# Own orders for the first and the last step of a fused attention and MoE kernel

### Which function is being tuned?

```python
x = x + attn(layernorm(x))      # x: (2, 1024, 128)
#   q, k, v = split(x @ qkv_w.T); rotary on q and k
#   scores = where(causal, q @ k.T / 8, -inf); softmax(scores) @ v; @ out_w.T
x = x + moe(layernorm(x))
#   probs = softmax(x @ gate_w.T); top 2 of 8 experts for each token
#   keep = counts <= 1.25 * 2048 / 8 ; an expert over that adds nothing
```

### What does the change do?

The two token turns on TensorE move from behind score tile (0,2) to behind (0,0) of the first frame. On VectorE the sine step moves from behind the maxima of (0,3) to behind those of (0,2), and the split of the turned tokens from behind the first maximum of (0,1) to behind the last of (0,0); on ScalarE the copies of the turned tokens move ahead of the exponential of (0,1). For the last step TensorE gets two lists of its own: the Q items leave the step's frame and go into the one after it, behind the transposes and the first output projection; the gate's turns go behind the second output projection.

```diff
-PE_EXTRA = {"first": placed("S02+: XT2 XT3", "Q12: XD0"), "over": placed("P14-: GT0 GT1", "Y1-: GL0 GT2 GL1")}
-ACT_EXTRA = {"first": placed("S011+: XC2 XC3"), "over": placed("P1-: GC0 GC1 GC2")}
-DVE_EXTRA = {"first": placed("S031+: XR1", "S011+: XL2 XL3"), "last": placed("Y11-: GN0"), "over": placed("Y00-: GN1")}
+PE_EXTRA = {"first": placed("S00+: XT2 XT3", "Q12: XD0"), "over": placed("Y1-: GT0 GT1 GL0 GT2 GL1")}
+PE_LAST = [i for i in PE_ORDER if i[0] != "Q" or i[1]]
+PE_OVER = items("T110- T100- T112- T102- T111- Y0- Q13- Q12- P10- P12- P14- Y1-")
+ACT_EXTRA = {"first": placed("S030+: XC2 XC3"), "over": placed("P1-: GC0 GC1 GC2")}
+DVE_EXTRA = {"first": placed("S021+: XR1", "S000+: XL2 XL3"), "last": placed("Y11-: GN0"), "over": placed("Y00-: GN1")}
...
-        def run(eng, order, step, extra):
+        def run(eng, order, step, extra, last=None, over=None):
             assert all(anchor in order for added in extra.values() for anchor in added)
 
-            def frame(p, b, added):
+            def frame(p, b, added, order=order):
...
-            frame(PAIRS - 1, 1, extra.get("last", {}))
-            frame(PAIRS - 1, 2, extra.get("over", {}))
+            frame(PAIRS - 1, 1, extra.get("last", {}), last or order)
+            frame(PAIRS - 1, 2, extra.get("over", {}), over or order)
...
-            run(pe, PE_ORDER, step, PE_EXTRA)
+            run(pe, PE_ORDER, step, PE_EXTRA, PE_LAST, PE_OVER)
```

### What does the profiler show before the change?

The page is one execution under the profiler, slowest core; times in us unless marked ns, Lnnn a source line. Parts: engine busy times, 40 slices in busy tenths (PEclk is TensorE's granted clock), DMA queues, the critical chain, the costliest instruction groups (busy, mean ns, idle before and its releaser), DMA issues.

```text
span 549.7 us, 12621 instructions
## 1 busy us (share of the span) xinstructions
PE 492.5 (90%) x4066; PEld 341.6 (62%) x4066; DVE 426.4 (78%) x1367; ACT 315.6 (57%) x736; POOL 253.4 (46%) x149
## 2 busy tenths in 40 slices
PE   1657799999999999999999999999999999988632
PEld 1324476767766676776676767677666767656522
DVE  5847677878787887969697978787878879695257
ACT  1317483848576666657584838485766666554200
POOL 2701918091817363553628180918173635500435
PEclk9998999999999999999999999999999999999955
DMA  6101716162525344352617171715253443506020
GB/s 184 77 0 40 191 40 169 57 159 55 157 56 162 72 129 96 113 121 79 145 61 169 43 182 42 172 37 159 52 162 72 129 96 104 123 4 141 1 77 0
DMA packets 25928, 53.97 MB, mean 98 GB/s; under 512 B 5936, under 2 KB 13360, under 8 KB 25904
## 3 DMA queue, kind: packets, MB, share of 16 engines
q1 hardware_dynamic: 25040, 52.45, 36.9%
q10 hardware_dynamic: 864, 1.22, 0.6%
HBM read 4.36 MB, written 1.05 MB: 10 GB/s over the span
## 4 chain that ended last, share of the span: by engine, by line
PE 82%; POOL 6%; DVE 6%; issue 4%; ACT 1%; DMA 1%; SPq 0%; POOLq 0%; DVEq 0%; ACTq 0%
PE s_ps L1005 25%; PE ring_ps L1018 14%; PE o_ps L1050 13%; PE o_ps L1032 9%; PE ring_ps L1066 5%; PE ring_ps L987 5%; PE ring_ps L978 3%; PE ring_ps L980 3%; PE ring_ps L979 3%; DVE y L816 1%; POOL qk_r L550 1%; POOL qk L540 1%; POOL qk_swap L540 1%; PE s_ps L933 1%; DVE qk_r L856 1%
## 5 line engine op out<-in xcount | busy, mean ns | idle before, releaser
L638 ACT ACTIVATE p_head<-p_head,neg_max 128x512 f32<-128x512 f32 (+7 forms) x256 | 195.3, 765 | 31.1 <-DVE neg_max L788 31.1
L788 DVE CUSTOM_DVE_ANT_0 p_head<-s_ps,mask 128x512 f32<-128x512 f32 (+7 forms) x256 | 186.6, 754 | 31.6 <-issue 31.5
L540 POOL TENSOR_TENSOR qk<-qk,cos_s 128x1024 f32<-128x1024 f32 x30 | 71.1, 2371 | 222.5 <-DMA qk_swap<-qk 222.5
L1005 PE MATMUL s_ps<-qk_r 64*128 64x512 f32 (+3 forms) x768 | 158.7, 525 | 10.4 <-DVE neg_max L788 8.5
L1005 PEld LDWEIGHTS s_ps<-qk_r 64*128 64x128 f32 x768 | 66.8, 190 | 67.6 <-issue 57.2
L1018 PE MATMUL ring_ps<-ident,p_head 128*128 128x128 f32 x672 | 95.0, 278 | 2.4 <-ACT pt L645 1.2
L1018 PEld LDWEIGHTS ring_ps<-ident,p_head 128*128 128x128 f32 x672 | 75.5, 141 | 24.0 <-issue 11.8
L650 ACT ACTIVATE o_t<-o_ps 128x512 f32<-128x512 f32 x32 | 19.1, 597 | 117.5 <-PE o_ps L1050 117.5
L816 DVE SCALAR_TENSOR_TENSOR y<-ring_ps,inv_sum,y 128x128 f32<-128x128 f32 x256 | 70.4, 344 | 20.0 <-PE ring_ps L1066 18.5
L1050 PE MATMUL o_ps<-pt,v 128*64 128x256 f32 (+3 forms) x640 | 79.5, 395 | 0.7 <-ACT pt L645 0.7
L796 DVE COPY pt<-ring_ps 128x512 f32<-128x512 f32 (+2 forms) x112 | 63.7, 602 | 21.2 <-PE ring_ps L1018 21.1
(11 more groups left out here) (92 smaller groups left out, 384.8 us busy)
## 6 DMA issues: line engine op xcount, KB each, us to landing
regrouped<-by_block SPq DMA_DIRECT2D x256, 120.0 KB, 2.3
qk_swap<-qk SPq DMA_DIRECT2D x64, 256.0 KB, 2.4
y<-in_x SPq DMA_DIRECT2D x4, 256.0 KB, 7.1
w_qk<-in_qkv_wT SPq DMA_DIRECT2D x8, 128.0 KB, 2.2
out_y<-y SPq DMA_DIRECT2D x1, 1024.0 KB, 5.1
cos_s<-in_cos ACTq DMA_DIRECT2D x1, 512.0 KB, 4.4
sin_s<-in_sin ACTq DMA_DIRECT2D x1, 512.0 KB, 5.7
w_v<-in_qkv_wT SPq DMA_DIRECT2D x8, 64.0 KB, 1.9
```

The source lines that it names most:

```text
L540: pool.tensor_tensor(dst[:, hf, :, :], dst[:, hf, :, :], rotary(tab, hf), ALU.mult).then_inc(rope_part, 1)
L638: nc.scalar.activation(rows, rows, ACT.Exp, scale=-1.0, bias=neg_max[:, n:n + 1], accum_out=row_sum[:, b % 2, c, h, j:j + 1]).then_inc(pro ...
L788: nc.vector.tensor_tensor_reduce(probs[c][h][:, p_off(c, j):p_off(c, j) + w], s_bank(c, j, h)[:, 0:w], mask[:, 8 * P - w:8 * P], -1.0, 3.4 ...
L1005: mm = nc.tensor.matmul(s_bank(c, j, h)[:, 512 * hf:512 * hf + width], qk_r[rows, b % 2, c, 0, j * P:(j + 1) * P], qk_r[rows, b % 2, hf, 1 ...
```

### How long did it take before?

| what | value |
|---|---|
| median of three runs | 551.72 us |
| profiled execution, its own time | 551.52 us |
| its span | 549.7 us |
| TensorE matmul busy | 492.5 us (90%) |
| VectorE busy | 426.4 us (78%) |
| ScalarE busy | 315.6 us (57%) |
| GpSimd busy | 253.4 us (46%) |
| share of TensorE in the chain that ended last | 82% |

### Did it help?

Faster: a run takes 1.4% less time than it did.

The time fell from 551.55 to 543.95 us (medians; after: 543.39 to 544.48 in four runs). The ratio is 0.9863, interval 0.9842 to 0.9885: faster by 7.6 us, and the forecast was 544.2. The profiled execution took 544.48 us, the longest of the four, with a span of 542.7 where it had been 549.7.

The account below looks back on a forecast made before the run. TensorE was taken to set the pace in the middle, so time changes only before and after its steady run: 551.7 - 6.0 (start) - 1.5 (end) = 544.2 us, range 541.5 to 547.5.

Parts of the forecast that it names:

- The chain at the start: First frame: the small score product starts near 25.9 us, not 30.70, and large tile (1,3) near 31.7, 6.0 us earlier.
- The forecast's own stages: First frame: small product ends near 27.1 us; two maxima of 0.4, sine step 1.2 plus about 1.2, three maxima about 1.0.
- The steady run should move by the whole 6.0: Behind the large tile: turned tokens ready by about 33 us, before the first projection reading them, so all 6.0 us carry.
- The end: Last step: VectorE's copies end near 510.8 us, not 511.4; the second output ends near 520.0, not 521.6; 1.5 us won.
- the forecast's way to end slower: Idle TensorE before the first output drops its clock, 8.4 us more; half the start's gain lost; about 556 us, chance 0.02.

### Why was the prediction right, and where it was not?

**The main cause is the start.** With the new orders of the first frame alone the kernel took 544.67 us against 552.31, ratio 0.9865 (0.9836 to 0.9894); the whole change measured 0.9863 and, a second time, 0.9862. In the profiled execution the start gave 5.09 of the 7.04 us by which the last write came earlier, and the end 1.95. The steady run hands the start's gain on whole: from the second score tile behind the large one to the second output of the step before the last it took 453.05 to 453.28 us in all eight traces, before and after.

**How near the number came is in part luck.** The forecast was 544.2 us, of which 6.0 at the start and 1.5 at the end; 543.95 was measured. In the profiled execution the start was worth 0.9 less than forecast and the end 0.45 more, and from one execution to another the start alone varied by 2.9.

**The chain at the start: right.** The forecast was that the small score product would no longer wait behind the token turns, that the sine step would come after GpSimd was through, and that the large score tile would start 6.0 us earlier. It started 6.52 us earlier (31.22 for 37.74). The forecast's own stages add up to a start near 31.3, not the 31.7 that it used, which makes up most of the difference. With the sine step put back behind the maxima of (0,3) it started at 34.05: 3.7 us come with the turns and what belongs to them moved, 2.8 more with the sine step moved. Beside GpSimd the sum of that step took 2.80 us and GpSimd's product 2.90; apart they took 1.22 and 1.90. The Trainium skill says of this, in GPSIMD Engine Reference, section Specifications, that GpSimd shares its way to the on-chip memory with VectorE instructions that have two inputs there; the trace agrees, with those four numbers. That the sine step came after GpSimd was through held in two of the profiled executions with this order; in the four others its product began 1.0 to 1.2 us before GpSimd was through and took 2.06 to 2.27 us, not 1.22.

**"The steady run should move by the whole 6.0": wrong as a fixed sum.** The step that failed is the assumption that the work between the large tile and the steady run keeps its pace. In the profiled execution 5.09 us of the 6.52 arrived, because TensorE ran the next score tile (3.36 us for 2.51 before) and the projections at a granted clock of 0.50, which is 1.2 GHz, until almost 44 us. With the same orders at the start, five profiled executions moved the steady run by 5.09, 5.98, 6.67, 6.69 and 7.96 us, while the large score tile started within 0.55 us in all five (30.89 to 31.44). From there to the second score tile behind it they took 9.89 to 13.01 us, and 11.68 before the change; what differs is how long TensorE's work took at either level of the clock. One experiment bears on the cause: TensorE's idle time ahead of the score tile behind the large one was filled with transposes that nobody reads. In its one profiled execution the clock stayed at 1.00 and the tile took 1.77 us, where it took 2.63 to 3.36 in the five without filling, and the run was 2.9 us ahead of the profiled whole change at the last step. But one execution without filling, whose large tile itself ran at the upper level (1.99 us for 3.79), came as far. So the traces show that the level of the clock makes the spread; that filling would win it each time isn't shown. The Trainium skill says in TensorE: Matmul & The Clock Gate, Part 1, that the lower level is the default, that activity lifts it, and that the moment differs from run to run; the traces agree, with clocks of 0.50 and 1.00 and the five numbers above.

**The end: the direction right, its size and its cause not.** The forecast gave the end 1.5 us by adding up the stages in a row, from VectorE's copies to the second output. It measured 1.95, 1.94 and 1.92 us in three traces (in the third with the idle time partly filled). In the profiled execution the copies ended 0.2 us earlier than forecast, and the stages overlap by 0.07 and 0.17 us at two joints, which a sum of their lengths misses. In two other traces with this end it was 0.3 us, since the clock was at 0.50 and the train's values took 4.26 and 4.92 us, not 3.50. A fall of the clock in the idle time ahead of the first output was the forecast's way to end slower; it came in three of four traces without filling and cost time in two of them, 1.6 to 1.7 us where 8.4 had been named. What the forecast didn't see is that the two moves at the end work against each other. With the gate's turns alone moved behind the outputs and the train's values in their old place, the stretch from the second output of the step before the last to the last write was 3.32 us shorter than before, and the kernel took 542.10 us against 544.67 with the old end on the same chip. Putting the train's values off costs 1.4 us of that: the transposes now wait 2.36 us for VectorE's sums, the first output up to 2.05 for its copies, and the last output 0.85 for the evacuation, up to 5.3 us together, where in their old place the waits come to 3.7 (1.61 + 0.75 + 1.37).

**What stays open.** The difference between the whole change and the start alone is smaller than the intervals of the times (0.9862 and 0.9863 beside 0.9865); what the end is worth is known from the traces, execution by execution, and not from the times. Why the clock rises sooner in one execution than in another with the same orders wasn't settled.

### What carries over to other kernels?

At the ends of a kernel, list for each in-order queue what stands ahead of the item on the path and what that waits for: a short wait of an unneeded item (the token turns for GpSimd, the gate's turns for its normalization) holds everything behind it. Move one thing at a time there: of two moves that both removed a wait, one gave 3.3 us and the other took 1.4 back. And where TensorE comes out of idle time, count the first few microseconds of its work at either level of its clock, as a range and not as the lengths of one trace.

### What did the runs show of the hardware that was not expected?

The same start with the same instructions ended between 5.1 and 8.0 us ahead of the trace before. The large score tile started within 0.55 us in all of these traces; the work behind it, at either level of the clock, made the rest. Idle times of 2.36 and 2.05 us at the end left the clock at its upper level in one execution, while it fell in three others with the same orders there.

Where VectorE and GpSimd met, the instruction that began first kept its length and the other one's was longer. Before the change the sine step's product began at 25.77 us, 0.07 ahead of GpSimd's product: it took 1.22 us and GpSimd's 2.90 for 1.90. The sine step's sum then began at 27.02, inside GpSimd's product, and took 2.80 for 1.22. With the start's new orders alone GpSimd's product was ahead, at 25.88: it took 1.90, and the sine step's product, from 26.80, took 2.06.

The recorded clock early in the trace before doesn't fit the lengths there. It shows 1.00 at the large score tile:

```profile
38.00:40.00 2.00, 2.00 (x6) 0.91 (x8) 0.00 (x0) 0.00 (x0) 0.00 (x0) 1.00 0.00 0
```

but that tile took 3.78 us there (from 37.74), as it did after at a recorded 0.50 (3.79), and 1.99 in the execution in which it ran fast. So for a first stretch it is worth comparing the recorded clock with the length of a known instruction.
